# The last nine units of a recurrence: sums of neighbouring steps moved from VectorE to TensorE, decays to SBUF, products two units ahead, and the next weights fetched earlier

## The chip, the cores and the metric

The kernel runs on all eight cores of one Trainium2 chip. Each core has two of the sixteen sequences and works alone. The time is the device time of the slowest core in microseconds. A core has TensorE (matrix products, written to PSUM), VectorE, ScalarE, GpSimd (which cannot reach PSUM) and SyncE, which here only issues DMAs.

## The reference

Four layers one after the other, on x of 16 x 256 x 512 in fp32: cross attention to a context, a second attention in one wide head, an RWKV block (a time mix with a recurrence, then a channel mix), and an attention with an MLP. The change lies in the recurrence of the third layer and in the step behind it:

```python
w = jnp.exp(-jnp.exp(time_decay + jnp.tanh(xw @ td_w1) @ td_w2)).reshape(b, l, h, s_)
r, k, v = ...                      # each (b, l, 32 heads, 16)
s0 = state[:, 2:2 + s_].reshape(b, h, s_, s_)
def step(s, rkvw):
    r_t, k_t, v_t, w_t = rkvw
    a = k_t[..., :, None] * v_t[..., None, :]
    out = jnp.einsum('bhi,bhij->bhj', r_t, u * a + s)
    s = a + w_t[..., :, None] * s
    return (s, out)
_, out = jax.lax.scan(step, s0, rkvw)
og = out.reshape(b, l, h, s_)
og = ((og - mean) / sqrt(var + 1e-05)).reshape(b, l, e) * gn_w + gn_b
x1 = x + og * g @ Wo.T
xc = _ln(x1, ln2_w, ln2_b)         # then the channel mix: Wfr, Wfk, Wfv
```

## The kernel before

Work on a core goes in phases A (first attention), B (wide attention), C (the time mix), D (channel mix), E (second attention) and F (MLP). Each phase writes one program per engine, as a list of turns and steps; the order of the instructions on an engine is the order in which the program for that engine is written, and engines wait for one another by semaphores. `program`'s helper names: `PE` is TensorE, `DVE` VectorE, `ACTE` ScalarE, `POOL` GpSimd, `SP` SyncE. `banks` are the eight PSUM banks of 128 x 512 fp32; in phase C `kb` is banks 0 and 1 (k), `FA` 2 and 3, `YB` 4 (the output sums), `WB` 5 (decays), `FB` 6 and 7. In the trace's names `vbank` stands for some of these and `bank` for others; a matrix product in fp32 has two records there.

Phase C (`time_mix`) has turns c = 0 to 3 of 16 steps (32 half steps). In turn c the front of sequence c runs (mixes, projections to r, k, v, g, decay), beside the recurrence of sequence c-1, whose work is cut into 16 **units**, 32 for both sequences; `units(c, s, lag)` says which unit stands at a step. A unit is 128 partitions (8 heads x 16 rows i of the state), four columns j of the state and 256 steps of time. Its work:

- SyncE copies v of the unit, spread over the rows, from HBM into one of eight places `Vk` (L1137, 512 KB, five steps ahead; it waits until TensorE has reduced the unit that used the place, `red`).
- VectorE multiplies by k (`product_kv`, L1571, one unit ahead), so that `Vk` holds a = k v.
- VectorE adds neighbouring steps (`add_pairs`, L1581): the recurrence runs over 128 pairs of steps, since k of the first step of each pair has been multiplied by the second step's decay. The sums go to `Kp`, one of three places in SBUF; column 0 of each is filled by ScalarE with the initial state (`put_s0`, L1418).
- ScalarE writes the pair decays for four units at a time into `WB` (`decay_in`, L1353).
- VectorE scans (`unit`, L1591): state = decay x state + sum, from `WB` and `Kp` into `Sx`, one of three places.
- GpSimd multiplies by r (`multiply`, L1110), after the scan and, so as not to run beside the pair sum of the next unit, after that sum too. The last unit's multiplication is VectorE's.
- TensorE reduces over the rows (`reduce`, L1272) into `YB`; VectorE evicts four by four (`evict_y`, L1598).

In turn c = 2 the front has no sequence left, and the steps beside units 19 to 31 finish sequence 0: ScalarE squares and takes roots, VectorE inverts them (L1611), TensorE widens 1/std (`widen_std`, L1302), VectorE normalizes (L1619) and gates by g (`gate_z`, L1118), TensorE projects with the output weight (L2020), VectorE adds the residual (L2031) and takes statistics (L287), GpSimd makes 1/std (L297, L299), VectorE normalizes x1 (L305), TensorE turns it (L208). After unit 31 VectorE mixes (L2290) and TensorE starts the channel mix with the key weight (L2084). The channel mix's four weights (output, key, receptance, value: indices 0 to 3, 1 MB each) go to the places of phase C's weights; SyncE issues them in turn c = 2 at steps 1, 4, 7 and 10, between the copies of v.

## Time and profile before

| | |
|---|---|
| time, median of 2 runs | 675.85 us (675.38 to 676.33) |
| profiled execution, time | 673.6 us |
| profiled execution, span of the slowest core (5) | 671.9 us |
| spans of the eight cores | 664.6 to 671.9 us |
| TensorE busy | 565.8 us (84%) |
| VectorE busy | 382.5 us (57%) |
| ScalarE busy | 262.2 us (39%) |
| GpSimd busy | 153.5 us (23%) |
| VectorE's pair sums, 32 | 24.9 us |
| VectorE's products with k, 32 | 38.8 us |
| VectorE's scans, 32 | 38.8 us |
| GpSimd's multiplications with r, 31 | 66.4 us |

Busy shares are means over phases with different limits; TensorE's is high in the other phases and low in the stretch that the change touches. Times in rows of the trace are microseconds from the start of the core's span. In a timeline each row is one instruction, or several of the same kind that follow one another; instructions of VectorE overlap their successor by some 0.08 us, so the distance of two starts is what one costs.

### The profile page before, as it was taken

The numbers are of one execution on the slowest core, as the hardware profiler recorded it, in microseconds if no ns is written. First come the engines' busy times: TensorE is split into PE (matmuls) and PEld (weight loads), VectorE is DVE, ScalarE is ACT, GpSimd is POOL, SyncE is SP. The second block draws the span as 40 slices with busy tenths as digits, with TensorE's granted clock in tenths as the row PEclk, the third lists the DMA queues.
The fourth block names the chain that finished last, engine by engine and source line by source line (L and its number), as shares of the span: only waits on it lengthen the run. The fifth ranks groups of instructions, "written<-read, shape, count | busy, mean of one in ns | idle before, by whom it ended". The sixth has DMA issues, their size and how long they took to land. (4 is left out here: it accounts for less than half of the span.)

```text
span 671.9 us, 9071 instructions; the slowest of 8 cores (664.6 to 671.9 us)
## 1 busy us (share of the span) xinstructions
PE 565.8 (84%) x3417; PEld 437.7 (65%) x3417; DVE 382.5 (57%) x768; ACT 262.2 (39%) x611; POOL 153.5 (23%) x92
## 2 busy tenths in 40 slices
PE   3889899979968997899845389988989778989997
PEld 3877577658946774567522164647867557967996
DVE  3675545422454568999996954845565663146211
ACT  2757585413220221031250032324484774457320
POOL 1000055002000114876654400001000252421000
PEclk9899979989986997699876679987999787989999
DMA  8700250016500355344578306201000910040000
GB/s 237 208 2 1 64 188 0 1 32 172 166 2 0 73 124 128 118 125 107 138 183 212 113 0 189 94 31 36 1 1 23 307 49 1 1 140 1 33 1 31
DMA packets 31227, 56.02 MB, mean 83 GB/s; under 512 B 5888, under 2 KB 10608, under 8 KB 31184
## 3 DMA queue, kind: packets, MB, share of 16 engines
q1 hardware_dynamic: 30032, 54.40, 29.0%
q10 hardware_dynamic: 1152, 1.05, 0.6%
q8 instruction: 27, 0.44, 0.3%
q14 instruction: 16, 0.13, 0.1%
HBM read 53.35 MB, written 2.10 MB: 83 GB/s over the span
## 5 line engine op out<-in xcount | busy, mean ns | idle before, releaser
L1110 POOL TENSOR_TENSOR weights_raw<-C_S,C_rT 128x1024 f32<-128x1024 f32 x31 | 66.4, 2142 | 55.6 <-DVE C_K L1581 54.2
L266 POOL TENSOR_TENSOR weights_lo<-weights_raw,weights_lo 128x2048 fp32r<-128x2048 f32 x6 | 27.5, 4575 | 125.2 <-ACT weights_lo L260 125.2
L1165 PE MATMUL vbank<-C_mix,weights_raw 128*128 128x256 f32 x192 | 46.5, 400 | 0.0
L173 PE MATMUL bank<-E_sides_lo,weights_lo 128*128 128x256 f32 x312 | 43.7, 300 | 3.1 <-PEq L277 1.9
L173 PEld LDWEIGHTS bank<-E_sides_lo,weights_lo 128*128 128x128 f32 x312 | 41.4, 206 | 5.3 <-issue 3.9
L1571 DVE TENSOR_TENSOR weights_raw<-weights_raw,vbank 128x1024 f32<-128x1024 f32 x32 | 38.8, 1211 | 8.7 <-DMA weights_raw<-act_vT 8.5
L1165 PEld LDWEIGHTS vbank<-C_mix,weights_raw 128*128 128x128 f32 x192 | 37.8, 200 | 8.3 <-issue 2.6
L666 ACT ACTIVATE A_late_raw<-A_late_raw,A_smin 128x256 f32<-128x256 f32 x64 | 32.0, 502 | 27.9 <-DVE A_smin L792 27.7
L1272 PE MATMUL bank<-weights_raw,C_gather 128*32 128x256 f32 x256 | 23.6, 455 | 22.1 <-POOL weights_raw L1110 11.7
L666 ACT ACTIVATE E_late_raw<-E_late_raw,E_smin 128x256 f32<-128x256 f32 x64 | 31.9, 501 | 20.4 <-DVE E_smin L792 20.2
L792 DVE CUSTOM_DVE_ANT_0 A_late_raw<-vbank,A_late_raw 128x256 f32<-128x256 f32 x64 | 24.3, 418 | 25.8 <-PE vbank L483 25.7
L1591 DVE TENSOR_TENSOR_SCAN C_S<-bank,C_K 128x512 f32<-128x512 f32 x32 | 38.8, 1212 | 0.0
L792 DVE CUSTOM_DVE_ANT_0 E_late_raw<-vbank,E_late_raw 128x256 f32<-128x256 f32 x64 | 24.3, 419 | 22.1 <-PE vbank L483 22.1
L2503 DVE TENSOR_TENSOR F_hp_lo<-F_h,F_hp_hi 128x512 fp32r<-128x512 f32 x16 | 11.6, 738 | 34.3 <-ACT F_hp_hi L2489 34.3
L499 PE MATMUL bank<-ident,E_late_raw 128*128 128x128 f32 x128 | 22.5, 304 | 10.1 <-DVE E_late_raw L802 4.5
L1272 PEld LDWEIGHTS bank<-weights_raw,C_gather 128*32 128x32 f32 x256 | 6.3, 118 | 34.5 <-issue 17.5
L499 PE MATMUL bank<-ident,A_late_raw 128*128 128x128 f32 x128 | 21.1, 290 | 6.5 <-DVE A_late_raw L802 3.5
L499 PEld LDWEIGHTS bank<-ident,E_late_raw 128*128 128x128 f32 x128 | 15.4, 153 | 16.4 <-ACT E_late_raw L666 8.6
L1581 DVE TENSOR_TENSOR C_K<-weights_raw 128x508 f32<-128x508 f32 x32 | 24.9, 779 | 0.0
L173 PE MATMUL bank<-A_sides_lo,weights_lo 128*128 128x256 f32 (+1 forms) x132 | 23.6, 329 | 1.0 <-DVE A_V L868 1.0
L499 PEld LDWEIGHTS bank<-ident,A_late_raw 128*128 128x128 f32 x128 | 14.8, 146 | 12.3 <-ACT A_late_raw L666 5.6
L1507 DVE SCALAR_TENSOR_TENSOR C_mix<-vbank,vectors,C_sx 128x256 f32<-128x256 f32 x32 | 13.4, 476 | 16.6 <-PE vbank L1177 16.5
(365 smaller groups left out, 1384.3 us busy)
## 6 DMA issues: line engine op xcount, KB each, us to landing
weights_raw<-act_vT SPq DMA_DIRECT2D x32, 512.0 KB
weights_raw<-in_L_xattn_fc_w SPq DMA_DIRECT2D x3, 1024.0 KB, 10.2
E_late_raw<-in_L_xattn_proj_w SPq DMA_DIRECT2D x2, 1024.0 KB, 8.8
Z_raw<-in_xT SPq DMA_DIRECT2D x2, 512.0 KB, 10.7
A_raw<-in_ctx SPq DMA_DIRECT2D x2, 512.0 KB, 7.7
A_late_raw<-in_L_WqT SPq DMA_DIRECT2D x4, 256.0 KB, 8.4
A_late_raw<-in_L_WkT SPq DMA_DIRECT2D x2, 512.0 KB, 10.9
A_late_raw<-in_L_WvT SPq DMA_DIRECT2D x2, 512.0 KB, 11.4
```

Source lines behind the costliest of these rows:

```text
L173: ins = PE.matmul(out, lhs[x], rhs[y], start=first and i == 0 and j == 0, stop=last and i == n - 1 and j == 2)
L266: POOL.tensor_tensor(self.pairs[i][1], self.raws[i], self.pairs[i][0].bitcast(F32), ALU.subtract).then_inc(*self.lo.inc())
L499: ins = PE.transpose(tb[:, kt * T + t * P:kt * T + (t + 1) * P], sm[h % NS][:, t, kt * P:(kt + 1) * P], ident[:, :])
L666: ins = ACTE.activation(sm[h % NS][:, t, :], sm[h % NS][:, t, :], ACT.Exp, scale=-1.0, bias=smin_t[:, t, h:h + 1], accum_out=ssum[:, t, h: ...
L792: DVE.tensor_tensor_reduce(out=sm[h % NS][:, t, :], in0=sb[h % NS][:, t * T:(t + 1) * T], in1=mb[b % 2][:, :], scale=1.0, scalar=FMAX, op0 ...
L1110: engine.tensor_tensor(Vk[N % NV][:, :, :].rearrange("p j (t e) -> p j t e", e=2), Sx[N % NX][:, :, :, None].broadcast_to([P, JQ, TP, 2]), ...
L1165: ins = PE.matmul(bank[:, c * T:(c + 1) * T], w[:, k, m * P:(m + 1) * P], xT[:, k, :], start=k == 0, stop=k == KC - 1)
L1272: ins = PE.matmul(YB[32 * j:32 * (j + 1), G % 2 * T:(G % 2 + 1) * T], gather[:, q, :], Vk[N % NV][:, j, :], start=q == 0, stop=q == QN - 1)
L1507: ins = DVE.scalar_tensor_tensor(mf[i % 3][:, m, :], bank[c2][:, c * T:(c + 1) * T], stack[:, KC * f + m:KC * f + m + 1], sx[:, m, :], ALU ...
L1571: DVE.tensor_tensor(Vk[N % NV][:, :, :], Vk[N % NV][:, :, :], kb[g // 2][:, None, g % 2 * T:(g % 2 + 1) * T].broadcast_to([P, JQ, T]), ALU ...
L1581: DVE.tensor_tensor(Kp[N % NX][:, :, 1:TP], v[:, :, 0:T - 2:2], v[:, :, 1:T - 2:2], ALU.add).then_inc(*paired_dve.inc())
L1591: DVE.tensor_tensor_scan(Sx[N % NX][:, :, :].rearrange("p j t -> p (j t)"), WB[:, :], Kp[N % NX][:, :, :].rearrange("p j t -> p (j t)"), 0 ...
```

## The change

For units 23 to 31 (`SUMS_ON_PE` is 23) TensorE makes the pair sums: two products with the identity, of the even and of the odd columns of a, summed in PSUM, and a third small one that puts the initial state into column 0. The sums go in turn to banks 6, 7 and 5. The scan of these units reads the sums from PSUM and the decays from a new SBUF tile `decay_late`, which ScalarE writes (`decay_in_late`); `put_s0` and `add_pairs` are left out for them, and GpSimd's multiplication waits for the scan alone from unit 22 on. VectorE's product with k of these units runs two units ahead instead of one. Since banks 6 and 7 are taken, sequence 0's widened 1/std and its turned x go to banks 2 and 3. The channel mix's weights are issued each as soon as the last product with the weight that held its place is done, from turn 1, step 7, to turn 2, step 1.

```diff
+                SUMS_ON_PE = UN * B - 9
+                sums = (*FB, WB)
...
                 def multiply(engine, N, done):
...
-                    if N + 1 < UN * B:
+                    if N + 1 < SUMS_ON_PE:
                         engine.wait_ge(*paired_dve(N + 2))
...
-                    FETCH_AT = (1, 4, 7, 10)
+                    FETCH_AT = {(B - 1, 7): (0, 8 * (B - 1) + 2), (B - 1, 13): (2, 8 * (B - 1) + 5), (B - 1, 15): (3, 8 * (B - 1) + 7),
+                                (B, 1): (1, 8 * B)}
...
-                            if c == B and s in FETCH_AT:
-                                if s == FETCH_AT[0]:
-                                    SP.wait_ge(*mmp(8 * B))
-                                prefetch(FETCH_AT.index(s))
-                                if s == FETCH_AT[0]:
+                            if (c, s) in FETCH_AT:
+                                i, read = FETCH_AT[c, s]
+                                SP.wait_ge(*mmp(read))
+                                prefetch(i)
+                                if c == B:
...
+                    def sum_pairs(N):
+                        n, q, g = N - SUMS_ON_PE, N % QN, N % UN // QN
+                        v, to = Vk[N % NV], sums[n % 3][:, :].rearrange("p (j t) -> p j t", t=TP)
+                        PE.wait_ge(*kv(N + 1))
+                        if n < 2:
+                            PE.wait_ge(*cv(2 * B))
+                            PE.wait_ge(*pv(2 * B))
+                        else:
+                            PE.wait_ge(*scanned(N - 2))
+                        if n == 0:
+                            PE.wait_ge(*s0_made(B))
+                        for e in range(2):
+                            PE.matmul(to[:, :, 1:TP], ident[:, :], v[:, :, e:T - 2:2], start=e == 0, stop=e == 1)
+                        PE.matmul(to[:, :, 0:1], ident[:, :], s0[B - 1][:, g, q:RS:QN, None], start=True, stop=True).then_inc(*summed.inc())
...
                     def squares(b, c2):
                         PE.wait_ge(*sq(2 * b + c2 + 1))
                         if b:
-                            PE.wait_ge(*after.x1_made(NT * b))
+                            PE.wait_ge(*after.xc(2 * b))
...
                     def widen_std(b):
+                        to = FB if b else FA
...
+                            if c2 == 0:
+                                PE.wait_ge(*(scanned(UN * B) if b else std(NT)))
...
                         for s in range(2 * UN):
-                            done = units(c, s // 2, 2)
+                            lead, done = units(c, s // 2, -2), units(c, s // 2, 2)
+                            if lead is not None and lead >= SUMS_ON_PE and s % 2 == 0:
+                                sum_pairs(lead)
...
+                    def decay_in_late(G):
+                        g = G % KC
+                        ACTE.wait_ge(*w_pair(B))
+                        if G * QN > SUMS_ON_PE:
+                            ACTE.wait_ge(*scanned(QN * G))
+                        else:
+                            ACTE.wait_ge(*consts(3 + QN + 5))
+                        ACTE.activation(decay_late[:, :].rearrange("p (j t) -> p j t", t=TP)[:, :, 1:TP],
+                                        wl2[B - 1][:, g:g + 1, 0:TP - 1].broadcast_to([P, JQ, TP - 1]), ACT.Exp, scale=-1.0).then_inc(*w_put_late.inc())
...
+                        if n >= 0:
+                            DVE.wait_ge(*w_put_late(G - SUMS_ON_PE // QN + 1))
+                            DVE.wait_ge(*summed(n + 1))
+                            DVE.tensor_tensor_scan(Sx[N % NX][:, :, :].rearrange("p j t -> p (j t)"), decay_late[:, :],
+                                                   sums[n % 3][:, :], 0.0, ALU.mult, ALU.add).then_inc(*scanned.inc())
+                            return
...
-                            if ahead is not None and s % 2 == 0:
+                            lead = units(c, s // 2, -2)
+                            if ahead is not None and ahead < SUMS_ON_PE and s % 2 == 0:
                                 product_kv(ahead)
                                 if now is None:
                                     add_pairs(ahead)
+                            if lead is not None and lead >= SUMS_ON_PE and s % 2 == 0:
+                                product_kv(lead)
...
-                self.turned_to = banks[6:8]
+                self.turned_to = [banks[2:4], banks[6:8]]
```

SyncE, the issues of turns 1 and 2; `weights_raw<-act_vT` are copies of v (the first x8 in the second fence are units 8 to 15). Before:

```order
L1137 DMA weights_raw<-act_vT 128x1x1024 x18
L229 DMA weights_raw<-in_L_WoT 128x4x512
L2296 DMA C_xaT<-in_ctxT 128x4x1
L1137 DMA weights_raw<-act_vT 128x1x1024 x3
L229 DMA weights_raw<-in_L_WfkT 128x4x512
L1137 DMA weights_raw<-act_vT 128x1x1024 x3
L229 DMA weights_raw<-in_L_WfrT 128x4x512
L229 DMA weights_raw<-in_L_WfvT 128x4x512
```

After:

```order
L1144 DMA weights_raw<-act_vT 128x1x1024 x8
L229 DMA weights_raw<-in_L_WoT 128x4x512
L1144 DMA weights_raw<-act_vT 128x1x1024 x6
L229 DMA weights_raw<-in_L_WfrT 128x4x512
L1144 DMA weights_raw<-act_vT 128x1x1024 x2
L229 DMA weights_raw<-in_L_WfvT 128x4x512
L1144 DMA weights_raw<-act_vT 128x1x1024 x2
L229 DMA weights_raw<-in_L_WfkT 128x4x512
L2342 DMA C_xaT<-in_ctxT 128x4x1
L1144 DMA weights_raw<-act_vT 128x1x1024 x6
```

Three weights have moved ahead of the last copies of v, and the output weight ahead of the first of sequence 1's second half.

VectorE around the normalization of sequence 0's output, from the product of unit 24 to the gating. Before (L1571 product, L1591 scan, L1581 pair sum, L1619 normalization, L1598 eviction, L1118 gating):

```order
L1571 TENSOR_TENSOR weights_raw<-weights_raw,vbank 128x1024
L1591 SCALAR_TENSOR_TENSOR C_S<-bank,C_K 128x512
L1581 TENSOR_TENSOR C_K<-weights_raw 128x4x127
L1619 TENSOR_TENSOR Z_raw<-C_yT,bank 128x512 x2
L1571 TENSOR_TENSOR weights_raw<-weights_raw,vbank 128x1024
L1591 SCALAR_TENSOR_TENSOR C_S<-bank,C_K 128x512
L1581 TENSOR_TENSOR C_K<-weights_raw 128x4x127
L1571 TENSOR_TENSOR weights_raw<-weights_raw,vbank 128x1024
L1591 SCALAR_TENSOR_TENSOR C_S<-bank,C_K 128x512
L1581 TENSOR_TENSOR C_K<-weights_raw 128x4x127
L1571 TENSOR_TENSOR weights_raw<-weights_raw,vbank 128x1024
L1598 TENSOR_TENSOR C_yT<-bank,C_cvT 128x512
```

After (the same instructions are L1608, L1628, L1662, L1641, L1125):

```order
L1608 TENSOR_TENSOR weights_raw<-weights_raw,vbank 128x1024
L1628 SCALAR_TENSOR_TENSOR C_S<-C_decay_late,bank 128x512
L1662 TENSOR_TENSOR Z_raw<-C_yT,vbank 128x512 x2
L1608 TENSOR_TENSOR weights_raw<-weights_raw,vbank 128x1024
L1628 SCALAR_TENSOR_TENSOR C_S<-C_decay_late,bank 128x512
L1608 TENSOR_TENSOR weights_raw<-weights_raw,vbank 128x1024
L1628 SCALAR_TENSOR_TENSOR C_S<-C_decay_late,bank 128x512
L1608 TENSOR_TENSOR weights_raw<-weights_raw,vbank 128x1024
L1641 TENSOR_TENSOR C_yT<-bank,C_cvT 128x512
L1125 TENSOR_TENSOR Z_raw<-Z_raw,C_gT 128x1024
```

The pair sums are gone, and a product stands two units ahead of its scan.

TensorE around the projection of sequence 0 (L1272 and L1280 are reductions, L1302 and L1324 the widened 1/std, L2020 and L2066 the projection's halves). Before:

```order
L1302 MATMUL bank<-ident,C_sq 128x128 x8
L1272 MATMUL bank<-weights_raw,C_gather 32x256 x16
L2020 MATMUL vbank<-weights_raw,Z_raw 128x512 x4
L1272 MATMUL bank<-weights_raw,C_gather 32x256 x4
L2020 MATMUL vbank<-weights_raw,Z_raw 128x512 x4
L1272 MATMUL bank<-weights_raw,C_gather 32x256 x16
```

After (L1297 and L1298 are the sums; from unit 28's on):

```order
L1297 MATMUL bank<-weights_raw,ident 128x4x127 x2
L1298 MATMUL bank<-C_s,ident 128x4
L1280 MATMUL bank<-weights_raw,C_gather 32x256 x4
L2066 MATMUL vbank<-weights_raw,Z_raw 128x512 x4
L1297 MATMUL bank<-weights_raw,ident 128x4x127 x2
L1298 MATMUL bank<-C_s,ident 128x4
L1280 MATMUL bank<-weights_raw,C_gather 32x256 x4
L2066 MATMUL vbank<-weights_raw,Z_raw 128x512 x4
```

A sum now stands behind each half of the projection, and the widening behind unit 25's sum.

## Rows read from the trace of the kernel before

**Rows 1.** Stretch: us, busy (instructions) PE, PEld, DVE, ACT, POOL; clock, DMA share, GB/s.

```profile
340.00:360.00 20.00, 5.66 (x40) 4.15 (x40) 15.71 (x20) 8.45 (x20) 10.81 (x6) 0.60 0.68 190
...
400.00:420.00 20.00, 19.67 (x63) 11.05 (x62) 8.64 (x17) 3.50 (x6) 0.92 (x2) 1.00 0.55 160
```

**Rows 2.** Timeline of VectorE: start, duration, instruction, idle time before it.

```profile
336.54 1.21 DVE L1571 TENSOR_TENSOR weights_raw<-weights_raw,vbank 128x1024 f32<-128x1024 f32 x1
...
341.06 1.22 DVE L1571 TENSOR_TENSOR weights_raw<-weights_raw,vbank 128x1024 f32<-128x1024 f32 x1 [0.67 <-DMA weights_raw<-act_vT]
342.20 0.54 DVE L1611 RECIPROCAL C_s<-C_s 128x64 f32<-128x64 f32 x1
...
344.83 1.21 DVE L1571 TENSOR_TENSOR weights_raw<-weights_raw,vbank 128x1024 f32<-128x1024 f32 x1
...
347.68 1.27 DVE L1619 TENSOR_TENSOR Z_raw<-C_yT,bank 128x512 f32<-128x512 f32 x2
...
355.37 1.22 DVE L1571 TENSOR_TENSOR weights_raw<-weights_raw,vbank 128x1024 f32<-128x1024 f32 x1 [3.58 <-DMA weights_raw<-act_vT]
...
359.35 0.68 DVE L1598 TENSOR_TENSOR C_yT<-bank,C_cvT 128x512 f32<-128x512 f32 x1
359.95 1.71 DVE L1118 TENSOR_TENSOR Z_raw<-Z_raw,C_gT 128x1024 f32<-128x1024 f32 x1
...
369.36 1.22 DVE L1571 TENSOR_TENSOR weights_raw<-weights_raw,vbank 128x1024 f32<-128x1024 f32 x1 [3.14 <-DMA weights_raw<-act_vT]
...
373.97 1.28 DVE L2031 TENSOR_TENSOR X<-vbank,X 128x512 f32<-128x512 f32 x2
...
377.92 0.66 DVE L1581 TENSOR_TENSOR C_K<-weights_raw 128x508 f32<-128x508 f32 x1
378.50 1.21 DVE L1571 TENSOR_TENSOR weights_raw<-weights_raw,vbank 128x1024 f32<-128x1024 f32 x1
...
382.32 2.80 DVE L305 TENSOR_SCALAR C_xn<-X,C_agg,C_rstd 128x512 f32<-128x512 f32 x2 [0.90 <-POOL C_rstd L299]
385.05 1.21 DVE L1591 TENSOR_TENSOR_SCAN C_S<-bank,C_K 128x512 f32<-128x512 f32 x1
```

**Rows 3.** VectorE's products from 299 to 388 us, grouped: busy, mean ns, idle before.

```profile
L1571 DVE TENSOR_TENSOR weights_raw<-weights_raw,vbank 128x1024 f32<-128x1024 f32 x19 | 23.0, 1212 | 8.0 <-DMA weights_raw<-act_vT 7.9
```

**Rows 4.** Timeline of TensorE.

```profile
361.72 5.11 PE L2020 MATMUL vbank<-weights_raw,Z_raw 128*128 128x512 f32 x8 [0.46 <-DVE Z_raw L1118]
...
393.80 3.75 PE L2084 MATMUL vbank<-C_yT,weights_raw 128*128 128x256 f32 x8 [2.41 <-DVE C_yT L2290]
397.35 2.60 PE L1302 MATMUL bank<-ident,C_sq 128*128 128x128 f32 x16
...
405.46 7.10 PE L2020 MATMUL vbank<-weights_raw,Z_raw 128*128 128x512 f32 x16 [0.33 <-PEq L277]
```

**Rows 5.** Busy time by shorter stretches, columns as in the first group.

```profile
308.00:330.00 22.00, 19.90 (x123) 14.70 (x125) 21.79 (x28) 4.76 (x13) 13.23 (x8) 1.00 0.52 126
...
354.00:358.00 4.00, 0.00 (x0) 0.00 (x0) 2.63 (x3) 0.21 (x1) 0.06 (x1) 0.50 0.52 196
362.00:370.00 8.00, 8.00 (x22) 3.13 (x23) 4.86 (x6) 0.83 (x3) 4.28 (x2) 0.84 1.06 212
...
352.00:366.00 14.00, 5.36 (x15) 2.24 (x16) 10.63 (x11) 0.47 (x2) 6.34 (x3) 0.55 0.81 212
```

**Rows 6.** DMA issues from 325 to 385 us: size, median us to landing.

```profile
weights_raw<-in_L_WoT SPq DMA_DIRECT2D x1, 1024.0 KB, 19.2
```

**Rows 7.** Timeline of GpSimd.

```profile
358.45 2.14 POOL L1110 TENSOR_TENSOR weights_raw<-C_S,C_rT 128x1024 f32<-128x1024 f32 x1 [4.39 <-DVE C_K L1581]
...
378.72 2.14 POOL L1110 TENSOR_TENSOR weights_raw<-C_S,C_rT 128x1024 f32<-128x1024 f32 x1 [4.15 <-DVE C_K L1581]
```

**Rows 8.** Timeline of ScalarE.

```profile
365.74 0.60 ACT L1353 ACTIVATE bank<-C_wl 128x508 f32<-128x508 f32 x1 [7.76 <-DVE C_S L1591]
```

**Rows 9.** Products with the old weights from 300 us on, by tile: first and last start.

```profile
L1165 PE MATMUL vbank<-C_mix,weights_raw x50: 379/379/483, 299.8 to 324.2; 128*128 128x256 f32 x50
```

More of the change, by code:

```diff
@@ L1041, in time_mix @@
                 s2 = tile(ctx, "C_s2", [P, NT * RH])
+                decay_late = tile(ctx, "C_decay_late", [P, JQ * TP])
                 kb, FA, FB, YB, WB = banks[0:2], banks[2:4], banks[6:8], banks[4], banks[5]
@@ L1059, in time_mix @@
                 added_last = sig("C_added_last")
+                summed, w_put_late = sig("C_summed"), sig("C_w_put_late")
                 added, multiplied, w_pair, r_decayed, cvp, z_made = [
@@ L1074, in time_mix @@
                 DVE.memset(eps[:, :], EPS).then_inc(*consts.inc())
+                DVE.memset(decay_late[:, :], 0.0).then_inc(*consts.inc())
                 wide = sq_t[:, :, :].rearrange("p c t -> p (c t)")
@@ L1290, in widen_std @@
                     def widen_std(b):
+                        to = FB if b else FA
                         for c2 in range(2):
                             PE.wait_ge(*(spread_act if c2 else spread_dve)(b + 1))
-                            if b:
-                                PE.wait_ge(*after.xc(2 * (b - 1) + c2 + 1))
-                            elif c2 == 0:
-                                PE.wait_ge(*cv(2 * B))
-                                PE.wait_ge(*pv(2 * B))
+                            if c2 == 0:
+                                PE.wait_ge(*(scanned(UN * B) if b else std(NT)))
                             for i in range(2):
@@ L1325, in pe_program @@
                                     PE.wait_ge(*z_made(1))
-                                    PE.wait_ge(*std(NT))
+                                    PE.wait_ge(*zn(2))
                                 after.project(0, FA, range(s // 2 - 7, s // 2 - 6))
                             if c == B and s == 25:
-                                PE.wait_ge(*zn(2))
                                 after.turn(0)
@@ L1465, in act_program @@
                             if now is not None and now % QN == 0:
-                                decay_in(now // QN)
-                            if n is not None:
+                                if now < SUMS_ON_PE:
+                                    decay_in(now // QN)
+                                if now + QN > SUMS_ON_PE:
+                                    decay_in_late(now // QN)
+                            if n is not None and n < SUMS_ON_PE:
                                 put_s0(n)
@@ L1583, in unit @@
                     def unit(N):
-                        G = N // QN
+                        G, n = N // QN, N - SUMS_ON_PE
+                        if N >= NX:
+                            DVE.wait_ge(*multiplied(N - NX + 1))
+                        if n >= 0:
[4 more added lines that the diff above has]
+                            return
                         DVE.wait_ge(*w_put(G + 1))
@@ L1618, in normalize @@
                             DVE.wait_ge(*rbc(2 * b + c2 + 1))
-                            DVE.tensor_tensor(chunk2(Z[b], c2), chunk2(Z[b] if b == B - 1 else yT[b % 2], c2), as2(FB[c2]),
+                            DVE.tensor_tensor(chunk2(Z[b], c2), chunk2(Z[b] if b == B - 1 else yT[b % 2], c2), as2((FB if b else FA)[c2]),
                                               ALU.mult).then_inc(*zn.inc())
@@ L1645, in dve_program @@
                                 unit(now)
-                                if ahead is not None:
+                                if ahead is not None and ahead < SUMS_ON_PE:
                                     add_pairs(ahead)
@@ L2047, in turn @@
                         PE.wait_ge(*self.xc(2 * (f - 1) + c2 + 1))
-                    xpose(self.xn, self.turned_to[c2], c2).then_inc(*self.xposed.inc())
+                    xpose(self.xn, self.turned_to[f % 2][c2], c2).then_inc(*self.xposed.inc())
             def scale(self, f):
```

6 lines of the change are left out of this document (2 added, 4 removed).

## The prediction, made before the changed kernel ran

> **What bounds the kernel now.** I read first the busy times stretch by stretch. Between 340 and 360 us, in the last third of the recurrence, TensorE is busy 5.66 of 20 us and VectorE 15.71; between 400 and 420 TensorE 19.67 [rows 1]. So something else than TensorE sets the end up to about 394 us, and behind it TensorE does. Then VectorE's timeline: the reader is to see that its instructions stand back to back but for waits on landing copies of v, 0.67 us at unit 23's product, 3.58 at unit 26's, 3.14 at unit 29's [rows 2], 7.9 us in all [rows 3], and 0.90 us for GpSimd's 1/std. The stretch ends with scan 31 at 385.05, the multiplication with r, two reductions and the mix; TensorE begins the channel mix's keys at 393.80 and has little rest from there [rows 1, 4]. What moves scan 31 therefore moves the end. Last, the transfers: with copies of v alone the DMA share is 0.52 at 126 GB/s early and 0.52 at 196 GB/s late; with a weight beside them it is 1.06 at 212 GB/s [rows 5]. So I take it that a copy of v uses half of the 16 engines and costs 0.524 MB / 126 = 4.2 us, or / 196 = 2.7 us, of that half. A weight uses all of them, and the first lands 19.2 us after its issue [rows 6], which I read as its part in v's half queueing behind the copies issued before it.
>
> **The change part by part.** The units are 0 to 31, the changed ones 23 to 31.
>
> Pair sums. Nine additions leave VectorE. From the last one's start to the next instruction's is 378.50 - 377.92 = 0.58 us [rows 2], so 5.2 us. But only four of the nine (units 23 to 26) stand ahead of the gating of sequence 0's output (start 359.95), and one more product, 1.13 us from start to start, comes ahead of it: net -1.2 us there.
>
> The same sums on TensorE: two fp32 products of 508 columns a unit and one of 4. A whole projection, eight instructions of 512 columns (16 records, two for each), takes 7.10 us at full clock, 0.89 us each [rows 4]; two are 1.8, with the small one 1.9 us. With a reduction of some 0.6 us that is 2.5 us a unit. A product runs two units ahead, so 3.4 to 4.5 us of VectorE's scans and products stand between a product and its scan and hide the 1.9 us; without that cover each late sum would cost VectorE what it lacks. On the path lie the sums that stand behind or between TensorE's other work. (a) The widening of 1/std, 2.60 us [rows 4], now stands behind sum 25. VectorE comes to the normalization one scan (1.13) after product 25; TensorE has the first half after 1.9 + 1.3 and the second after 4.5: a wait of 2.1 us, then up to 0.7; I take 2.3. (b) Sum 29 and a reduction stand between the two halves of sequence 0's projection, on which VectorE's residual waits.
>
> Reductions and copies. Reduction N-4 now stands behind sum N, and copy N+4 behind that reduction's place. A loop of four units is then product 1.1, sum 1.9, reduction 0.6, and issue, copy and landing, some 7 us (product 26 began 355.37 - 344.83 = 10.5 us after product 24 with a weight between): 10.6 us or 2.7 us a unit, no more than VectorE or the copies take. Cost 0, at most 0.5 us a unit.
>
> Edits with one answer. The scan keeps its length: one operand in PSUM and one in SBUF, before and after. ScalarE writes decays in 0.60 us [rows 8], inside a product's 1.13. The nine fillings of column 0 go from a ScalarE that idles 7.76 us beside them [rows 8]: worth nothing. The turn of x into other banks and the squares' new wait follow instructions that ScalarE does first anyway. One memset of 512 columns more in VectorE's setup: 0 to 0.7 us, taken 0.
>
> GpSimd no longer waits for the next unit's pair sum. At unit 29 it starts its 2.14 us at scan 29's end (377.9) and not at 378.72 [rows 2, 7]; 1/std, the normalization of x and scan 31 stand behind it: -0.8 us. Does the freed GpSimd slow VectorE? The gating, two SBUF operands, took 1.71 us for 1024 columns beside a multiplication that began at 358.45; a product of as many columns, one operand in PSUM, 1.22 us [rows 2, 7]. Were the nine products slowed so, 9 x 0.49 = 4.4 us would be lost; I take 0, since only one of their operands lies in SBUF, as in the row that is not slowed. The Trainium skill, SBUF — State Buffer, "Who interferes with whom", says that of such instructions only one with two SBUF inputs contends with a GpSimd instruction that reads SBUF. By that rule the 0 stands, without it the 4.4 us is the bound.
>
> Weights. Now the output weight is issued behind copy 15, the receptance weight behind 21, the value weight behind 23, the key weight behind 25; before, the output weight behind 25, the key weight behind 28, two behind 31. The waits ahead of them on SyncE's queue name products with the old weights, the last of which ends at 324.2 [rows 9], so the copies queued behind them are not held. In v's half of the engines a weight is 0.52 MB, as much as a copy: 2.7 us at the late rate. Two weights (5.4 us) now stand ahead of copy 24 where none stood. The output weight meets the store of v, for which copy 16 waits: 0 to 2.7 us, taken 1.3. Against that, the rate was 126 GB/s before any weight and 196 after; if it is the mixing that does it, copies 22 to 24 gain 3 x 1.5 = 4.5 us; I take half, 2.3. Net +4.4 us, bounds -1 to +8, at product 24, which began at 344.83 without a wait [rows 2].
>
> The sum. From product 24 to the gating's end VectorE has five products and four scans (9 x 1.13), an inversion (0.9), normalization (1.2), eviction (0.6) and gating (1.6), 14.5 us, and wait (a): 16.8. Before it was 361.6 - 344.8 = 16.8 us as well, with 3.58 of waiting in it. So the gating ends at 361.6 + 4.4 = 366.0. Half a projection (3.6 at full clock), sum 29 (1.9), a reduction (0.6) and the other half (3.6) follow, less 0.6 of the residual that overlaps: the residual starts in effect at 375.1, where it was 373.97. From there residual, statistics and scan 29 (377.92 - 373.97 = 3.9), multiplication 2.2, 1/std 1.4 and normalization 2.7 are 10.2 us, before 11.1. Scan 31 starts at 385.3, 0.2 us later: **no change**. The additions' 5.2 and the landings' 7.9 us are given back to two weights ahead of the copies and to a projection for which VectorE now waits. The profiled execution took 673.6 us around a span of 671.9, the median of the runs is 675.85; I carry the shift over: 676 us.
>
> **The rivals.**
> 1. The copies no longer bind (faster). The stretch from 340 to 380 is rid of the weights, and at 196 GB/s a copy takes 2.7 us, less than a unit. From product 22 (336.54) to the gating's end VectorE then needs the old 25.1 us less 4.25 of waits less 1.2, plus wait (a): it ends at 358.5. Scan 31 is at 377.8, 7.3 us earlier: 668.6 us. For it: the late rate. Against it: where the weights go, at 308 to 330 us, it is 126 GB/s, and VectorE is busy 21.79 of 22 us with no slack to spend [rows 5].
> 2. The weights push the copies (slower). The copies stay at 4.2 us: product 24 comes 5.4 + 2.7 = 8.1 us later, half a weight and four copies, 19.5 us, lead to product 28 at 372.4, the gating ends at 375.8, scan 31 comes 10.1 us later: 686 us. It decides once product 28 begins after 362.4. For it: 126 GB/s held for 20 us. Against it: 196 GB/s with weights about.
> 3. TensorE at half clock (slower). A sum is then 3.6 us and half a projection the 5.11 us that its first half took [rows 4]: 14.3 instead of 9.1 us between gating and residual, 5.2 more: 681 us. The granted clock is 0.55 between 352 and 366 us, where TensorE is busy 5.36 of 14 us, and 1.00 between 308 and 330, where it is busy 19.90 of 22 [rows 5]; 0.5 is 1.2 GHz. With the sums it is busy some 2.5 us of every 2.4 to 3.1, nearer to the second row, so I take full clock. The Trainium skill, TensorE: Matmul & The Clock Gate, "Part 1: The HAM clock gate", has the throttled clock as the default that sustained activity lifts; by that the forecast's 676 stands, by the row at 0.55 the 681.
> 4. It does nothing where it counts: VectorE gets quicker, but the residual's place is set by transfers that are the same bytes in another order. That lies within 3 us of the forecast and is counted there.
>
> **How the numbers follow.** Forecast, 672 to 680: 0.45. Rival 1: 0.27. Rival 2: 0.13. Rival 3: 0.15. The range reaches just below rival 1 and short of rival 2, 667 to 685, and leaves out some 2 in 10, with the 4.4 us of slowed products inside. A measurement of this kernel can tell about 2% (13.5 us) from no change; 662.3 lies 6 us below rival 1 and 689.4 3 us above rival 2: faster 0.04, same 0.92, slower 0.04.
>
> **What would show it.** Right: VectorE's waits for v move to units 18 to 25 and last about as long as before; a wait for TensorE of 2 us at the normalization and of 1 to 4 at the residual; sums of 1.8 to 2 us; multiplications that start at the scans' ends; scan 31 near 385 us. Wrong: no wait for v at all (rival 1), product 28 after 370 (rival 2), a granted clock near half from 345 to 375 us (rival 3). If the copies' pace at 310 to 335 us doesn't suffer from weights beside them, my largest term is wrong.

## The result and the profile after

The changed kernel took 682.75 us (median of 11, 681.25 to 685.61), the kernel before 676.5 (median of 10). The ratio is 1.0101, 95% interval 1.0082 to 1.0120: about 7 us or 1.0% slower. That lies inside the predicted range and inside the 2% called "same", but the forecast was +0.2 us. In some executions of every kernel here cores run at a lower granted clock and take longer; the ratios and mean spans below leave those executions out.

The profiled execution of the changed kernel took 686.05 us, its slowest core is core 1 (span 684.3). The cores begin the recurrence up to 5 us apart, so the runs below are compared by a distance inside each core: start of scan 31 less start of product 15, mean of the eight cores, from VectorE's timelines. It was 73.3 us before and is 81.8 now; ahead of product 15 the kernels do the same (from product 0 to product 15 70.3 and 70.0 us). Each distance comes from one execution. In the kernel before it differs by 4.5 us from core to core, and that execution's mean span, 669.6 us, is 1 to 2 above the mean of the others, so as much of its 73.3 may be chance; where VectorE waits for no copy (e7 to e11 below) the cores lie within 1.6 us.

VectorE's timeline, core 1 (columns as in [rows 2]; L1608 product, L1634 and L1628 scan early and late, L1662 normalization, L1125 gating, L2077 residual):

```profile
323.47 1.22 DVE L1608 TENSOR_TENSOR weights_raw<-weights_raw,vbank 128x1024 f32<-128x1024 f32 x1 [1.81 <-DMA weights_raw<-act_vT]
...
329.09 1.22 DVE L1608 TENSOR_TENSOR weights_raw<-weights_raw,vbank 128x1024 f32<-128x1024 f32 x1 [2.09 <-DMA weights_raw<-act_vT]
...
345.72 1.22 DVE L1608 TENSOR_TENSOR weights_raw<-weights_raw,vbank 128x1024 f32<-128x1024 f32 x1 [2.31 <-DMA weights_raw<-act_vT]
351.41 1.22 DVE L1608 TENSOR_TENSOR weights_raw<-weights_raw,vbank 128x1024 f32<-128x1024 f32 x1 [4.47 <-DMA weights_raw<-act_vT]
...
353.49 1.21 DVE L1634 TENSOR_TENSOR_SCAN C_S<-bank,C_K 128x512 f32<-128x512 f32 x1
...
357.85 1.22 DVE L1608 TENSOR_TENSOR weights_raw<-weights_raw,vbank 128x1024 f32<-128x1024 f32 x1 [2.58 <-DMA weights_raw<-act_vT]
...
365.98 0.69 DVE L1662 TENSOR_TENSOR Z_raw<-C_yT,vbank 128x512 f32<-128x512 f32 x1 [2.15 <-PE vbank L1324]
...
372.70 1.22 DVE L1608 TENSOR_TENSOR weights_raw<-weights_raw,vbank 128x1024 f32<-128x1024 f32 x1 [0.18 <-DMA weights_raw<-act_vT]
...
374.91 1.22 DVE L1125 TENSOR_TENSOR Z_raw<-Z_raw,C_gT 128x1024 f32<-128x1024 f32 x1
...
386.70 0.69 DVE L2077 TENSOR_TENSOR X<-vbank,X 128x512 f32<-128x512 f32 x1 [3.25 <-PE vbank L2066]
...
393.31 2.80 DVE L305 TENSOR_SCALAR C_xn<-X,C_agg,C_rstd 128x512 f32<-128x512 f32 x2 [2.12 <-POOL C_rstd L299]
396.04 1.21 DVE L1628 TENSOR_TENSOR_SCAN C_S<-C_decay_late,bank 128x512 f32<-128x512 f32 x1
```

To be seen: waits for v at units 18, 19, 22, 23 and 24 (product 24 is the one at 357.85), the largest 4.47 us, where [rows 2] had one of 0.67 up to product 24; behind product 24 nearly none for v, but three of over 2 us for other engines. Product 23, which now runs two units ahead, stands in front of scan 21 (353.49), so scan 21 waits out that copy too. The group of products from 299 to 400 us, as in [rows 3]:

```profile
L1608 DVE TENSOR_TENSOR weights_raw<-weights_raw,vbank 128x1024 f32<-128x1024 f32 x19 | 23.1, 1214 | 14.2 <-DMA weights_raw<-act_vT 14.1
```

TensorE, as in [rows 4]: sum 23 after a long pause (353.82), the widening (L1324), the projection's halves (L2066) with sum 29 between them, the keys (L2130 at 404.15, before 393.80). The later sums run at full clock, at most 2.07 + 0.28 us.

```profile
353.82 3.61 PE L1297 MATMUL bank<-weights_raw,ident 128*128 128x508 f32 x4 [9.92 <-DVE C_pv L1577]
...
364.81 2.03 PE L1324 MATMUL vbank<-ident,C_sq 128*128 128x128 f32 x16
...
376.85 3.70 PE L2066 MATMUL vbank<-weights_raw,Z_raw 128*128 128x512 f32 x8
380.39 1.96 PE L1297 MATMUL bank<-weights_raw,ident 128*128 128x508 f32 x4
382.19 0.28 PE L1298 MATMUL bank<-C_s,ident 128*128 128x4 f32 x2
382.40 0.64 PE L1280 MATMUL bank<-weights_raw,C_gather 128*32 128x256 f32 x8
382.97 3.70 PE L2066 MATMUL vbank<-weights_raw,Z_raw 128*128 128x512 f32 x8
...
404.15 3.75 PE L2130 MATMUL vbank<-C_yT,weights_raw 128*128 128x256 f32 x8 [2.37 <-DVE C_yT L2336]
```

Busy time by stretches, as in [rows 1, 5]: VectorE falls from 15.71 to 10.50 us between 340 and 360, TensorE's clock is 1.00 between 360 and 380.

```profile
308.00:330.00 22.00, 18.70 (x106) 14.19 (x105) 17.89 (x21) 4.12 (x12) 12.44 (x7) 1.00 0.65 134
...
340.00:360.00 20.00, 9.07 (x32) 4.57 (x32) 10.50 (x15) 1.36 (x4) 6.27 (x4) 0.66 0.69 158
360.00:380.00 20.00, 17.73 (x93) 8.81 (x92) 16.43 (x16) 7.89 (x16) 11.86 (x7) 1.00 0.50 187
```

DMA issues of 255 to 345 us, as in [rows 6]: the three weights shown land 12.9 to 26.1 us after issue, and the store of v, for which copy 16 waits, 9.1 us after, where it was 5.7 in the kernel before.

```profile
weights_raw<-in_L_WoT SPq DMA_DIRECT2D x1, 1024.0 KB, 12.9
weights_raw<-in_L_WfrT SPq DMA_DIRECT2D x1, 1024.0 KB, 22.5
weights_raw<-in_L_WfvT SPq DMA_DIRECT2D x1, 1024.0 KB, 26.1
...
act_vT<-C_vT ACTq DMA_DIRECT2D x4, 128.0 KB, 9.1
```

### The profile page after: what moved, and what is told of

It reads as the page before. It is cut to its first block and busy times, and to the rows that moved or that the text cites. A ratio compares the mean times of both kernels' runs of the same rounds, so it can differ in the third digit from the quotient of the medians.

```text
span 684.3 us, 9146 instructions; the slowest of 8 cores (674.2 to 684.3 us)
## 1 busy us (share of the span) xinstructions
PE 585.5 (86%) x3471; PEld 447.2 (65%) x3471; DVE 377.7 (55%) x760; ACT 261.4 (38%) x603; POOL 152.9 (22%) x92
## 5 line engine op out<-in xcount | busy, mean ns | idle before, releaser
L1608 DVE TENSOR_TENSOR weights_raw<-weights_raw,vbank 128x1024 f32<-128x1024 f32 x32 | 38.8, 1213 | 14.7 <-DMA weights_raw<-act_vT 14.5
L173 PE MATMUL bank<-E_sides_lo,weights_lo 128*128 128x256 f32 x312 | 41.4, 290 | 3.1 <-PEq L277 1.9
L173 PEld LDWEIGHTS bank<-E_sides_lo,weights_lo 128*128 128x128 f32 x312 | 39.1, 195 | 5.3 <-issue 3.9
L1297 PE MATMUL bank<-weights_raw,ident 128*128 128x508 f32 x36 | 19.9, 679 | 13.2 <-DVE C_pv L1577 9.9
L1634 DVE TENSOR_TENSOR_SCAN C_S<-bank,C_K 128x512 f32<-128x512 f32 x23 | 27.9, 1214 | 0.0
L1280 PE MATMUL bank<-weights_raw,C_gather 128*32 128x256 f32 x256 | 22.4, 428 | 5.2 <-DVE C_yT L1641 4.4
L173 PEld LDWEIGHTS bank<-A_sides_lo,weights_lo 128*128 128x128 f32 x132 | 20.4, 203 | 4.8 <-issue 3.1
## 6 DMA issues: line engine op xcount, KB each, us to landing
A_late_raw<-in_L_WvT SPq DMA_DIRECT2D x2, 512.0 KB, 11.9
```

Source lines behind the costliest of these rows:

```text
L173: ins = PE.matmul(out, lhs[x], rhs[y], start=first and i == 0 and j == 0, stop=last and i == n - 1 and j == 2)
L1280: ins = PE.matmul(YB[32 * j:32 * (j + 1), G % 2 * T:(G % 2 + 1) * T], gather[:, q, :], Vk[N % NV][:, j, :], start=q == 0, stop=q == QN - 1)
L1297: PE.matmul(to[:, :, 1:TP], ident[:, :], v[:, :, e:T - 2:2], start=e == 0, stop=e == 1)
L1608: DVE.tensor_tensor(Vk[N % NV][:, :, :], Vk[N % NV][:, :, :], kb[g // 2][:, None, g % 2 * T:(g % 2 + 1) * T].broadcast_to([P, JQ, T]), ALU ...
L1634: DVE.tensor_tensor_scan(Sx[N % NX][:, :, :].rearrange("p j t -> p (j t)"), WB[:, :], Kp[N % NX][:, :, :].rearrange("p j t -> p (j t)"), 0 ...
```

## The experiments

Theory A: the early weights delay the copies of v, and the copies bind. Theory B: the sums on TensorE with the product two units ahead cost the time. Theories C, D and E stand in the expectations. All runs in one table; "span" is the mean over cores and executions, with the difference to the kernel before on the same chip; "wait" is VectorE's wait ahead of products 16 to 31, mean of the profiled cores. A copy's landing is the end of its last packet.

| kernel | ratio, 95% interval | span, us | scan 31 behind product 15 | wait |
|---|---|---|---|---|
| before | 1 | 667.8 to 668.5 | 73.3 | 5.0 |
| changed | 1.0101 (1.0082 to 1.0120) | 676.7 | 81.8 | 11.9 |
| e1 old fetches | 1.0069 (1.0031 to 1.0108) | 671.6 (+3.0) | 74.1 | 6.3 |
| e2 fetches alone | 1.0087 (1.0050 to 1.0124) | 675.3 (+6.7) | 79.7 | 10.7 |
| e3 output weight late | 1.0106 (1.0053 to 1.0159) | 675.1 (+6.6) | 79.2 | 11.1 |
| e4 output weight early alone | 1.0060 (1.0026 to 1.0094) | 672.7 (+4.2) | 76.8 | 7.9 |
| e5 three weights last | 1.0007 (0.9973 to 1.0042) | 668.2 (+0.1) | 73.7 | 4.8 |
| e6 before, weights last | 0.9933 (0.9910 to 0.9957) | 666.1 (-2.0) | 69.2 | 0.3 |
| e7 sixteen engines, weights last | 0.9969 (0.9942 to 0.9997) | 666.7 (-1.4) | 71.8 | 0.1 |
| e8 sixteen engines | 0.9992 (0.9964 to 1.0019) | 667.6 (-0.5) | 71.8 | 0.1 |
| e9 before, sixteen engines | 0.9969 (0.9949 to 0.9989) | 666.3 (-1.6) | 69.0 | 0.1 |
| e10 order of TensorE | none | see below | 67.4 | 0.1 |
| e11 1/std first | 1.0138 (1.0091 to 1.0185), unclear | see below | 67.0 | 0.1 |
| e12 order alone | 1.0069 (1.0033 to 1.0106) | 672.9 (+4.5) | 79.0 | 13.9 |

**e1, old fetches.** In the changed kernel:

```diff
-FETCH_AT = {(B - 1, 7): (0, ...), (B - 1, 13): (2, ...), (B - 1, 15): (3, ...), (B, 1): (1, 8 * B)}
+FETCH_AT = {(B, 1): (0, 8 * B), (B, 4): (1, 8 * B), (B, 7): (2, 8 * B), (B, 10): (3, 8 * B)}
```

> The changed kernel with the four weight fetches back where they stood before (output weight behind copy 25, key weight behind 28, the other two behind 31); sums on TensorE, decays in SBUF and products two ahead stay. Theory A (the early weights delay the copies of v): product 24 goes back to about 345 us, scan 31 to 378 to 383, the time to 671 to 676 us, at or under the kernel before. Theory B (the sums on TensorE and the product two units ahead cost it): product 22 or 23 still waits, the time stays at 681 to 685 us. Theory C (the product two units ahead waits for a copy in front of two scans, which the early weights only make worse): some 677 to 680 us.

Scan 31 came 7.7 us back, as A has it, and products 16 to 22 waited for nothing. But the time did not fall below before's: 678.85 us, in C's interval. VectorE waits elsewhere now (core 4, columns as above; L1661 normalization, L1607 product):

```profile
353.70 0.69 DVE L1661 TENSOR_TENSOR Z_raw<-C_yT,vbank 128x512 f32<-128x512 f32 x1 [3.42 <-PE vbank L1323]
...
369.07 1.22 DVE L1607 TENSOR_TENSOR weights_raw<-weights_raw,vbank 128x1024 f32<-128x1024 f32 x1 [3.65 <-DMA weights_raw<-act_vT]
...
375.31 1.22 DVE L1607 TENSOR_TENSOR weights_raw<-weights_raw,vbank 128x1024 f32<-128x1024 f32 x1 [3.89 <-DMA weights_raw<-act_vT]
```

**e2, fetches alone.** In the kernel before:

```diff
-FETCH_AT = (1, 4, 7, 10)
+FETCH_AT = {(B - 1, 7): (0, ...), (B - 1, 13): (2, ...), (B - 1, 15): (3, ...), (B, 1): (1, 8 * B)}
```

> The kernel before with the four weights fetched as in the changed kernel (behind copies 15, 21, 23 and 25), nothing else. Theory A: the copies of v come as late as in the changed kernel (copy 22 some 9 us later), and without the sums on TensorE nothing is won back: 683 to 688 us. Theory B: 674 to 677 us, as before. Theory C: between, 677 to 681 us, with waits of VectorE's products for v but scans that keep their distance from them.

Scan 31 6.4 us later, copy 22 9.1 us later behind product 15 (32.4, before 23.3): the fetches alone make most of the loss. The time, 681.38 us, lies between what C and A expected. B, by which they would cost nothing, is out as the whole cause; since e1 is slower than before as well, so is A.

**e3, output weight late, and e4, output weight early alone.** In the changed kernel:

```diff
 # e3
+FETCH_AT = {(B - 1, 13): (2, ...), (B - 1, 15): (3, ...), (B, 1): (0, 8 * B), (B, 4): (1, 8 * B)}
 # e4
+FETCH_AT = {(B - 1, 7): (0, ...), (B, 1): (1, 8 * B), (B, 7): (2, 8 * B), (B, 10): (3, 8 * B)}
```

> The changed kernel with the output weight back behind copy 25; receptance and value weights behind copies 21 and 23 as changed, the key weight behind copy 28. Theory A, in two parts: if it is the output weight in front of the store of v that counts, copy 16 lands 3 us earlier and the time is 677 to 679 us; if it is the two weights ahead of copies 22 and 24, product 24 stays at 350 us or later and the time stays at 681 to 684 us. Theory B: 682 us.

> The changed kernel with the output weight behind copy 15 as changed, but the key weight behind copy 25 and the receptance and value weights behind 31. Theory A: copy 16 lands some 3 us later than before, copies 22 to 25 come without a weight ahead of them, the time is 674 to 679 us; the difference from the run with all fetches as before is what the output weight costs. Theory B: 682 us.

Landings behind product 15, us (copy 16, 19, 24): e1 -1.9, 10.5, 31.6; changed 1.3, 15.0, 42.7; e3 -1.8, 10.9, 38.0; e4 1.6, 14.0, 34.5. So the output weight puts copy 16 back by 3.4 us and scan 31 by 2.7 (e4 less e1); receptance and value weight put copy 24 back by 6.5 and scan 31 by 5.1 (e3 less e1). Together 7.8, and the changed kernel less e1 is 7.7: the two add up. At copy 24 the early weights are 11.1 us in all (changed less e1).

**e5 and e6, the three weights last.** In the changed kernel and in the kernel before:

```diff
 # e5
+FETCH_AT = {(B, 1): (0, 8 * B), (B, 8): (1, 8 * B), (B, 9): (2, 8 * B), (B, 10): (3, 8 * B)}
 # e6
-FETCH_AT = (1, 4, 7, 10)
+FETCH_AT = (1, 8, 9, 10)
```

> The changed kernel with the output weight behind copy 25 as before and the other three weights all behind copy 31, so that one weight only stands among the last copies of v. Theory A (landings bind, and weights ahead of a copy set them): the copies 28 to 31 land some 3 to 5 us earlier than with the old fetches, the 5 us of waits for them go, scan 31 stands 66 to 71 us behind product 15 (73.3 before, 74.1 with the old fetches, 81.8 in the changed kernel), the time is 670 to 675 us. Theory D (behind the normalization TensorE's order binds, sums between the projection's halves): scan 31 stays within 1 us of 74 behind product 15 although the waits for v are gone, 676 to 679 us.

> The kernel before with the key and receptance weights behind copy 31 too. Theory A: its 3.6 and 3.1 us waits at copies 26 and 29 shrink by the second, scan 31 comes 2 to 3 us earlier, 673 to 675 us. Theory D: the same for this kernel, as it has no sums on TensorE; so what separates it from the run beside it is what the sums on TensorE are worth where the landings do not bind.

e6 loses nearly all its waits for v, and scan 31 comes 4.1 us earlier where 2 to 3 were expected. It beats both kernels, by the widest margin of all runs: 0.7% under before, with a fetch order alone. e5 misses A's expectation: 4.8 us of waits stay, 1.5 of them at product 23, which stands two units ahead and comes too early for its copy (theory C), and 3.1 at products 30 and 31. Its copy 27 is issued 37.2 us behind product 15, in e6 31.7: the place for it comes free late. The reason is seen best in the next runs.

**e7 and e8, copies over sixteen engines.** v is stored twice, interleaved by head, and a copy reads 16 pieces 8 times instead of 8 pieces 16 times; e7 on e5, e8 on the changed kernel:

```diff
-src = d["vT"][b * D + n * GH * JQ:b * D + (n + 1) * GH * JQ, :].rearrange("(h j) t -> h (j t)", j=JQ)
+n = 2 * (b * D + n * GH * JQ)
+src = d["vT"][n:n + 2 * GH * JQ, :].rearrange("(h j) t -> h (j t)", j=JQ)
...
-             src[:, None, :].broadcast_to([GH, RS, JQ * T])).then_inc(*ld_v[N % NV].inc())
+             src[:, None, :].broadcast_to([2 * GH, RS // 2, JQ * T])).then_inc(*ld_v[N % NV].inc())
```

> The run with three weights last, and v stored twice, so that a copy of it reads sixteen different pieces (16 x 8 repeats) and not eight (8 x 16 repeats); the same bytes go to the same places. If a copy was held to half of the transfer engines, it now takes 2.5 to 3 us and not 4.2 where nothing is beside it, at a DMA share near 1. Theory A: no wait for v is left from unit 16 on but beside the output weight, scan 31 stands 64 to 70 us behind product 15, 668 to 674 us. Theory D: copies quicker, scan 31 still at 72 to 74 us, 676 to 678 us. If the copies are not held so: 4.2 us a copy, and the time of the run beside it.

> The changed kernel, its early weights included, and v stored twice as in the run beside it. If the weights cost the changed kernel its 8 us because they queue with the copies in one half of the engines: copies of 2.5 to 3 us, 5 us beside a weight, product 24 within 3 us of its place before, the time 672 to 677 us. If the early weights cost it in another way (the output weight in front of the store of v, now twice as long): copy 16 still lands 3 us or more late, 678 to 682 us.

Between 236 and 250 us, where copies go alone, the last columns (clock, DMA share, GB/s) of e5 and then of e7 read:

```profile
236.00:250.00 14.00, 14.00 (x71) 12.38 (x70) 9.02 (x15) 3.38 (x9) 2.99 (x2) 1.00 0.52 131
```

```profile
236.00:250.00 14.00, 14.00 (x71) 12.39 (x70) 8.44 (x14) 4.30 (x12) 2.98 (x2) 1.00 1.00 219
```

A copy takes 2.18 us instead of 4.17 (distances of landings 2 to 6). No wait for v is left in either run, though in e8 copy 16 still comes 3.6 us after e7's. At scan 31 the early weights cost nothing once the copies have all engines: e8 and e7 stand alike, at 71.8. So A is shown: the weights hurt through the landing of the copies. But without a wait for v scan 31 should then stand well ahead; it stands at 71.8, and A's time is met only in part. VectorE in e7, core 2, waits for engines alone:

```profile
352.71 0.69 DVE L1663 TENSOR_TENSOR Z_raw<-C_yT,vbank 128x512 f32<-128x512 f32 x1 [2.52 <-PE vbank L1324]
...
373.38 0.69 DVE L2078 TENSOR_TENSOR X<-vbank,X 128x512 f32<-128x512 f32 x1 [3.25 <-PE vbank L2067]
...
379.99 2.80 DVE L305 TENSOR_SCALAR C_xn<-X,C_agg,C_rstd 128x512 f32<-128x512 f32 x2 [2.12 <-POOL C_rstd L299]
```

**e9, the kernel before over sixteen engines.** e6 with the edit of e7.

> The kernel before with v stored twice and copied from sixteen pieces, and key, receptance and value weights behind copy 31; pair sums all on VectorE. It has what the changed kernel lacks least: no wait for v. Theory A with D (the early weights cost 8 us, and apart from them the sums on TensorE give nothing because of where they stand): scan 31 is 68.5 to 69.5 us behind product 15, as in the run of this kernel with weights last (69.2), so earlier than the 71.8 of the changed kernel without a wait for v; 670 to 673 us. Were the sums on TensorE worth what they take off VectorE, it would stand at 73 us or more.

69.0: with no wait for v in either, the kernel with all sums on VectorE is 2.8 us ahead of e7 at scan 31. Up to there the sums on TensorE are worth less than nothing where they stand (D). The time doesn't show it: both stand at 0.9969, as e7 takes 277.1 us from the keys to the end and e9 279.3 (means of the cores); why, no run tells. TensorE of e7 (core 2), then of e9 (core 2), shows the reduction of unit 19 (L1280, L1273), which sets copy 27 free:

```profile
337.56 1.06 PE L1206 MATMUL bank<-C_rk,C_byhead 128*128 128x256 f32 x2
342.80 3.39 PE L1297 MATMUL bank<-weights_raw,ident 128*128 128x508 f32 x4 [4.17 <-DVE C_pv L1578]
346.03 0.28 PE L1298 MATMUL bank<-C_s,ident 128*128 128x4 f32 x2
346.24 0.64 PE L1280 MATMUL bank<-weights_raw,C_gather 128*32 128x256 f32 x8
```

```profile
336.69 1.06 PE L1199 MATMUL bank<-C_rk,C_byhead 128*128 128x256 f32 x2
337.68 1.08 PE L1273 MATMUL bank<-weights_raw,C_gather 128*32 128x256 f32 x8
```

In e7 the reduction stands behind sum 23, and sum 23 waits for VectorE to read the coefficients out of its bank: 8.6 us later. Copy 27 is issued 36.0 us behind product 15, in e9 27.9. With copies on half of the engines this is what e5 pays at products 30 and 31 (3.1 us) and, with the key weight among the copies, e1 at 28 to 31 (5.3 us).

**e10 and e11, order.** e7, with TensorE's order changed at two places (e10), and also GpSimd's at one (e11):

```diff
 # e10, ahead of sum_pairs(lead)
+if c == B and s == 8:
+    widen_std(0)
+if c == B and s == 16:
+    after.project(0, FA, range(1, 2))
 # e11, GpSimd, ahead of multiply(POOL, before, multiplied)
+if c == B and s == 11:
+    after.root(0)
```

> The changed kernel with v stored twice and three weights last, and two places of TensorE's order: 1/std is widened ahead of sum 25 and not behind it, and the second half of the projection stands ahead of sum 29 and not behind it. Theory D (the sums in front of the widening and between the halves of the projection cost it): VectorE's wait at the normalization falls from 2.5 to 3.7 us to 0.3 to 1.5, that at the residual from 3.25 to some 0.7, scan 31 stands 66.5 to 68.5 us behind product 15 (71.8 in the run with the old places), 669 to 671 us. If something else binds there (GpSimd's 1/std, the copies, VectorE itself): 71 to 72 us and the same time.

> The run beside it, and GpSimd makes 1/std of x1 ahead of the multiplication of unit 29 and not behind it. VectorE waited 2.1 us for it in the changed kernel. Theory D: that wait goes to 0 to 0.3, scan 31 comes 1.8 to 2.1 us earlier still, 667 to 670 us. If the multiplication that is put off by it delays the last reductions as much: scan 31 earlier, the mix and the end not, the time of the run beside it.

Scan 31 went where D puts it, to 67.4 and 67.0, the earliest of all: 1.6 us ahead of e9, so well placed the sums on TensorE are worth 1.6 us there. Waits at the normalization, at the residual and at scan 30 of e10 (core 4):

```profile
350.66 0.69 DVE L1666 TENSOR_TENSOR Z_raw<-C_yT,vbank 128x512 f32<-128x512 f32 x1 [0.74 <-PE vbank L1324]
...
369.36 0.69 DVE L2081 TENSOR_TENSOR X<-vbank,X 128x512 f32<-128x512 f32 x1 [0.77 <-PE vbank L2070]
...
374.79 1.22 DVE L1632 TENSOR_TENSOR_SCAN C_S<-C_decay_late,bank 128x512 f32<-128x512 f32 x1 [1.89 <-PE bank L1298]
```

e11 gains 0.4 and not 2 us: in e10 the wait for 1/std had already fallen from 2.1 to 0.4 us, because scan 30 now waits 1.89 us for its sum. The times (683.4 and 683.8 us) say nothing of this: in each of the 14 executions at least two cores ran at a mean granted clock of 0.87 to 0.89, while beside them the kernel before had two such cores in 8 of 17 and e9 in 2 of 13. In e10 the cores at 0.91 to 0.93 have spans of 657.9 to 666.5 us, mean 662.6, below the mean span of every other kernel here; those at the low clock have 676.6 to 684.0. Core 0 and then core 2 of one execution of e10 (column 7 is the clock):

```profile
360.00:370.00 10.00, 10.00 (x35) 4.52 (x38) 9.31 (x12) 0.63 (x1) 6.43 (x3) 0.95 0.93 267
...
410.00:420.00 10.00, 10.00 (x26) 4.76 (x25) 3.29 (x6) 5.40 (x9) 0.11 (x1) 0.81 0.67 229
```

```profile
360.00:370.00 10.00, 10.00 (x33) 4.43 (x32) 9.39 (x11) 0.63 (x1) 6.43 (x3) 1.00 0.77 213
...
410.00:420.00 10.00, 10.00 (x32) 5.09 (x31) 5.54 (x11) 5.26 (x8) 0.00 (x0) 1.00 0.63 221
```

TensorE was busy without a pause from 350 to 370 us on both.

**e12, order alone.** The two places of e10 in the changed kernel.

> The changed kernel, its early weights and eight-piece copies included, with nothing but TensorE's order changed at two places: 1/std widened ahead of sum 25, the second half of the projection ahead of sum 29. Theory A with D: the waits for v up to unit 25 stay, so product 24 stays 43 to 45 us behind product 15 (43.7 in the changed kernel); behind it 2 to 4 us come back, scan 31 stands 77.5 to 80 us behind product 15 (81.8 in the changed kernel), 678 to 681 us if the clock holds. Theory E, from the two runs before this one (TensorE without a pause from 350 to 376 us makes the granted clock of some pairs of cores fall to 0.81 for the rest): here the copies leave TensorE pauses of 1 us and more up to 370 us, so few cores or none should fall; if two or more cores have a mean clock under 0.89 in most executions, the order of the projection by itself does it, and the time is 684 us or more.

Scan 31 2.8 us earlier than in the changed kernel (79.0), product 24 at 44.4 with its waits: A and D both hold. The span falls from 676.7 to 672.9. Two cores at a low clock appear in 3 of 12 executions (before 6 of 17), so here the order of the projection by itself does not cause them. Whether a TensorE without pauses does, or the chip of that call, stays open: e7 and e10 did not run on one chip.

## Why the prediction held in its range and missed in its steps

The range held by its width, 2 us from its upper end; the sum missed. At scan 31 it had +0.2 us, and the mean of the cores is +8.5. Of the 8 us between, 3.8 stand ahead of product 24 (the weights), 1.3 from there to the gating's end, 0.6 from there to scan 31 and 2.4 in the base, all on the slow side. Of the signs named, the units that wait and the waits for TensorE came (2.15 and 3.25 us); the waits for v, 14.1 against 7.9 us, and scan 31's place, 396.04, did not.

**What bounds.** Right: scan 31 sets the keys. They stand 8.1 us behind it (404.15 - 396.04) and stood 8.75 before [rows 2, 4]; the mean span grew by 8 to 9, scan 31 by 8.5.

**The copies use half of the engines.** Right; e7 takes a copy from 4.17 to 2.18 us. The Trainium skill, DMA: Bandwidth & Descriptors, "Why a DMA increments its semaphore by 16 and not by 1", has a transfer use the largest number up to 16 that divides the slowest dimension of both of its sides; 8 heads gave 0.52, 16 pieces 1.00, as it says.

**Weights: the step that failed, +4.4 us.** The mean of product 24 came 8.2 us later (43.75 less 35.54 behind product 15), its copy 10.0 us. The sum was 1.3 + 5.4 - 2.3. The output weight cost copy 19 4.2 us and not 1.3, 2.9 of it because copy 16 waited longer for the store of v. The two weights cost copy 24 a further net 5.8, where 5.4 less 2.3 was forecast: up to copy 24 nothing of a faster rate shows. So the term stood beyond its upper bound of 8 at the copy and just above it at the product; against e1, which lacks the early weights alone, product 24 is even 10.4 us later (33.37 there). Rival 2's early half was the case. Its second half was not, since copies 27 to 30, with no weight between them, landed each 2.5 to 2.7 us after the one before (core 1); so its 686 us is near only the slowest execution. Rival 2's sign, product 28 after 370 us, did come on core 1 (372.70), but with a wait for v of just 0.18 us: what came ahead of it, product 24 and wait (a), had put it there. These late copies show the faster rate with no weight beside them, so it is not the mixing; what it is, no run tells.

**Reductions and copies, "cost 0".** Wrong. I took a steady loop and overlooked the first turn of it: reduction 19 stands behind sum 23, which waits for other readers of its bank. Hidden in the changed kernel by the later weights, it is worth the 4.5 us between e5 and e6 together with the order of the projection and product 23's wait.

**Waits (a) and (b).** (a) 2.3 was 2.15 + 0.21. From product 24 to the gating's end 18.1 us went by in the mean where I had 16.8, as landings and a reduction (0.38) stood in between. (b) The way from the gating's end to scan 31 was 19.9 us, forecast 19.3, and the order of projection and sum is worth 2.6 of it (17.3 in e12).

**Pair sums, net -1.2, and (a).** Without waits for v (e7 less e9) product 24 is 2.7 us earlier, the normalization 3.4 later and the gating's end 3.2 later; the forecast's -1.2 + 2.3 made 1.1. What leaves VectorE comes back as a wait for the widening behind two sums.

**GpSimd, -0.8 us.** Right, and measured at -1.1: the multiplication of unit 29 starts 0.08 us after its scan ends, before 0.72, and the normalization of x begins 4.46 us after scan 29 does, before 5.55 (means of the cores). VectorE's wait for 1/std grew from 0.90 to 2.12 us all the same, because two additions and a product, 2.3 us, are gone from between. Core 1:

```profile
388.86 2.33 DVE L1628 TENSOR_TENSOR_SCAN C_S<-C_decay_late,bank 128x512 f32<-128x512 f32 x2
```

```profile
390.16 2.15 POOL L1117 TENSOR_TENSOR weights_raw<-C_S,C_rT 128x1024 f32<-128x1024 f32 x1 [6.20 <-DVE C_S L1628]
392.27 0.22 POOL L297 TENSOR_SCALAR C_rstd<-C_agg 128x2 f32<-128x2 f32 x1
```

**The base.** The 7.9 us of waits that were to vanish are core 5's [rows 3]; the mean of the eight cores is 5.0, and from product 24 to scan 31 core 5 takes 40.2 us where the mean takes 37.8. The slowest core carries the most accidents, so a term taken from its waits is too large.

**Rivals.** Rival 1 (copies no longer bind) is what e7 and e8 are; even there the kernel gains 1.6 us at scan 31, not 7.3, because of the order on TensorE. Rival 3 is false: clock 1.00 (2.4 GHz) from 360 to 380 us, where TensorE is busy 17.73 of 20 us, and sums of 2.35 us; only sum 23, after a pause of 9.92 us, took 3.61. Products beside GpSimd kept their length (1.21 us), so no part of the 4.4 us was lost to them.

## What to carry to other kernels

A prefetch pays only where its transfer meets nothing that binds: order transfers by when they are needed, and count how many engines each uses. When work moves to another engine, list what stands behind it there and what it itself waits for: a reduction behind a waiting sum held up buffers eight units later, and a sum in front of the widening and one between the projection's halves cost more, up to scan 31, than the additions had. Take the terms of a forecast from all cores, not from the slowest.
